# Routing and scattering tokens inside the attention steps of an adaLN mixture-of-experts block

## What was changed

The post part writes x1 and h2 into a row buffer in SBUF (`rows`, two of them), and the DRAM buffer `xh_s` is gone. A new part "route" in each step routes the tile whose post part ran in the step before: a running count per expert (`before`), two small matmuls for the rank, small operations on VectorE, ScalarE and GpSimd, and one indirect DMA from the row buffer. The tail has eight tiles in four pairs, each normed, routed and scattered by pair. The post part of tile 23 moves to the last step of the attention, and a step with only its routing follows.

```diff
-TAIL = TPB + 1
+TAIL = TPB
-GROUPS = [(0, 1)] + [(1 + 2 * k, 2) for k in range(TPB // 2)]
-LOTS = [(0, 2 * TPB), (2 * TPB, 3 * TPB), (3 * TPB, NT)]
+GROUPS = [(2 * k, 2) for k in range(TPB // 2)]
...
-    (4, 0, 1, (0,), ("late", "att", "post")),
-    (4, 0, 1, (1,), ("late",)),
+    (4, 0, 1, (0,), ("late", "att", "post", "route")),
+    (4, 0, 1, (1,), ("late", "post", "route")),
+    (4, 1, 2, (0,), ("route",)),
...
# SyncE
-                    sp.dma_start(xh_s[t][:, D:2 * D], x1[:, st.pp, :]).then_inc(post_out[st.pp], 16)
-                sp.dma_start(xh_s[t][:, 0:D], h2[:, st.pp, :]).then_inc(post_out[st.pp], 16)
...
-            with sp.Fori(1, LOTS[-1][0] // HS) as j:
-                for k in range(HS):
-                    sp.wait_ge(scattered[k], 16 * j)
-                    sp.dma_start(hs[:, k, 0:2 * D], xh_s[HS * j + k]).then_inc(hs_in[k], 16)
...
# TensorE, in a step
+                    if group == 0 and st.has("route"):
+                        pe.wait_ge(s["ranktaken"], st.of("ranktaken", 1))
...
+                    if st.has("route") and v == 1:
+                        if st.has("late"):
+                            pe.wait_ge(s["zevac"], st.of("zevac", 1))
+                        pe.wait_ge(s["picked"], st.of("picked", 1))
+                        pe.matmul(Z[:, 0:NE], tri[:, :], oh[:, 0, :], start=True, stop=False)
+                        pe.matmul(Z[:, 0:NE], ones[:, :], before[:, 0, :], start=False, stop=True).then_inc(s["ranked"], 1)
# TensorE, tail
+            pe.wait_ge(s["ranktaken"], TOTAL["ranktaken"])
             project_out(0)
             project_out(1)
+            gate_logits(0)
             project_out(2)
+            ranks(0)
+            gate_logits(1)
             project_out(3)
             ranks(1)
             gate_logits(2)
+            ranks(2)
             gate_logits(3)
+            ranks(3)
# ScalarE, in a step
+                    if st.has("route") and v == 0:
+                        act.wait_ge(s["shifted"], st.of("shifted", 1))
+                        act.activation(rb[:, 0, :], ra[:, 0, :], ACT.Exp, accum_out=r3[:, 0:1]).then_inc(s["summed"], 1)
# VectorE, behind the first norm's statistics and ahead of reduce(1)
+                if st.has("route"):
+                    tile = logits[:, bass.ds(st.tile - 1, 1), :].rearrange("p t e -> p (t e)")
+                    dve.wait_ge(auxb_free, st.n("auxb"))
+                    settle(dve, dve_passed)
+                    link(dve.tensor_reduce(r1[:, 0:1], tile, AX.X, ALU.max))
+                    dve.wait_ge(s["summed"], st.n("summed"))
+                    dve.tensor_scalar(ra[:, 0, :], tile, r1[:, 0:1], None, ALU.subtract).then_inc(s["shifted"], 1)
+                    dve.wait_ge(s["shifted"], st.of("shifted", 1))
+                    link(dve.scalar_tensor_tensor(rc[:, 0, :], ra[:, 0, :], 0.0, revj[:, :], ALU.is_ge, ALU.mult))
+                    dve.wait_ge(s["slotted"], st.n("slotted"))
+                    link(dve.tensor_reduce(r2[:, 0:1], rc[:, 0, :], AX.X, ALU.max))
+                    dve.tensor_scalar(oh[:, 0, :], rc[:, 0, :], r2[:, 0:1], None, ALU.is_equal).then_inc(s["picked"], 1)
...
# VectorE, ahead of reduce(2)
+                if st.has("route"):
+                    dve.wait_ge(s["ranked"], st.of("ranked", 1))
+                    link(dve.tensor_tensor(rc[:, 0, :], Z[:, 0:NE], oh[:, 0, :], ALU.mult))
+                    dve.tensor_reduce(rank[:, 0:1], rc[:, 0, :], AX.X, ALU.add)
+                    dve.tensor_tensor(before[:, 0, :], before[:, 0, :], oh[:, 0, :], ALU.add).then_inc(s["ranktaken"], 1)
+                    dve.wait_ge(s["summed"], st.of("summed", 1))
+                    dve.reciprocal(r4[:, 0:1], r3[:, 0:1]).then_inc(s["weighted"], 1)
# VectorE, tail
-            route_lot(0)
+            dve.wait_ge(s["slotted"], TOTAL["slotted"])
             norm_tail(0)
             norm_tail(1)
...
+            route_tail(0)
+            norm_tail(2)
+            route_tail(1)
+            norm_tail(3)
+            route_tail(2)
+            route_tail(3)
# GpSimd, behind the post part's h2
+                if st.has("route"):
+                    other = 1 - pp
+                    pool.wait_ge(s["ranktaken"], st.of("ranktaken", 1))
...
+                    pool.tensor_copy(slot_u[:, other:other + 1], r3[:, 1:2]).then_inc(s["slotted"], 1)
+                    pool.wait_ge(s["slotted"], st.of("slotted", 1))
+                    pool.wait_ge(filled, 16 * FILLS)
+                    pool.indirect_dma_start(slots_s, bass.IndirectOffsetOnAxis(slot_u[:, other:other + 1], 0), rows[:, other, :], None,
+                                            bounds_check=NE * CAP - 1, oob_is_err=False).then_inc(sent[other], 16)
```

More of the change, by code:

```diff
@@ L70 @@
     "h2": dict(post=1),
-    "dlink": dict(ln=2, post=2), "plink": dict(ln=1, post=2, proj=1),
+    "shifted": dict(route=1), "summed": dict(route=1), "picked": dict(route=1), "ranked": dict(route=1),
+    "ranktaken": dict(route=1), "weighted": dict(route=1), "slotted": dict(route=1),
+    "dlink": dict(ln=2, post=2, route=4), "plink": dict(ln=1, post=2, proj=1, route=4),
 }
@@ L228, in adaln_block @@
         logits = sb("logits", [P, NT, NE])
-        slot_u = sb("slot_u", [P, NT], U32)
-        gates = sb("gates", [P, NT])
+        slot_u = sb("slot_u", [P, 2 + TAIL], U32)
+        tri = sb("tri", [P, P])
+        ones = sb("ones", [P, P])
+        revj = sb("revj", [P, NE])
+        token = sb("token", [P, NT])
+        ra = sb("ra", [P, 2, NE])
+        rb = sb("rb", [P, 2, NE])
+        rc = sb("rc", [P, 2, NE])
+        oh = sb("oh", [P, 2, NE])
+        before = sb("before", [P, 2, NE])
+        r1, r2, r3, r4, keepm, rank = (sb(n, [P, 2]) for n in ("r1", "r2", "r3", "r4", "keepm", "rank"))
         mhalf = sb("mhalf", [P, 1])
@@ L240, in adaln_block @@
         pt = sb("pt", [P, D])
-        x1 = sb("x1", [P, 2, D])
+        rows = sb("rows", [P, 2, ROW])
+        x1, h2 = rows[:, :, D:2 * D], rows[:, :, 0:D]
         xn2 = sb("xn2", [P, D])
-        h2 = sb("h2", [P, 2, D])
         h2T = sb("h2T", [P, NC, P])
@@ L312, in adaln_block @@
         b2B = sb("b2B", [P, NW, D])
[L313 to L317, removed]
         assert top[0] <= place["hTh"]
@@ L401, in adaln_block @@
         route = sem("route")
-        tail_z0 = sem("tail_z0")
+        sent = [sem(f"sent{k}") for k in range(2)]
+        tail_marked = sem("tail_marked")
         tail_z = sem("tail_z")
@@ L414, in adaln_block @@
         tail_scattered = sem("tail_scattered")
-        route_exp0 = sem("route_exp0")
-        route_exp = sem("route_exp")
+        tail_shifted = sem("tail_shifted")
+        tail_summed = sem("tail_summed")
         onehot = sem("onehot")
@@ L499, in step @@
                     sp.dma_start(xp[:, st.pp, :], x_d[t]).then_inc(zx_in[st.pp], 16)
-                    if isinstance(st.b, int) and st.b == B:
+                    if isinstance(st.b, int) and st.b == B and st.pp == 0:
                         load_tail(st)
@@ L537, in load_slots @@
                 sp.dma_start(xb[:, pp, :, :], slots_s[bass.ds(e * CAP, CAP), :].rearrange("(i p) d -> p i d", p=P)).then_inc(xb_in[pp], 16)
-            for k in range(2):
-                sp.wait_ge(post_out[k], 48 * ((T0 + 1 - k) // 2) + ONE)
-            for k in range(HS):
[L543 to L549, removed]
-            with sp.Fori(1, LOTS[-1][0] // HS) as j:
-                for k in range(HS):
-                    sp.wait_ge(scattered[k], 16 * j)
-                    settle(sp, sp_passed)
-                    sp.dma_start(hs[:, k, 0:2 * D], xh_s[HS * j + k]).then_inc(hs_in[k], 16)
[L555 to L562, removed]
+            for k in range(NW):
+                load_expert(sp, k, k)
+            for n, (u0, size) in enumerate(GROUPS):
+                sp.wait_ge(tail_h2, n + 1)
+                sp.dma_start(out_d[T0 + u0:T0 + u0 + size].rearrange("t p d -> p t d"),
+                             th[:, u0:u0 + size, D:2 * D]).then_inc(tail_out, 16)
+            for k in range(2):
+                sp.wait_ge(post_out[k], 16 * (T0 // 2) + ONE)
+                sp.wait_ge(sent[k], 16 * (T0 // 2))
+            sp.wait_ge(tail_scattered, 16 * TAIL)
+            sp.wait_ge(tail_out, 16 * len(GROUPS))
             for k in range(NW):
@@ L598, in _ @@
             pe.wait_ge(wide_lo, 2)
+            pe.wait_ge(moe_const, 6)
             pe.wait_ge(const_in, 64)
@@ L719, in _ @@
             pe.wait_ge(s["zevac"], TOTAL["zevac"])
+            pe.wait_ge(s["ranktaken"], TOTAL["ranktaken"])
             def project_out(n):
                 u0, size = GROUPS[n]
-                pe.wait_ge(*((tail_z0, 16) if n == 0 else (tail_z, 32)))
+                pe.wait_ge(tail_z, 32)
                 for u in range(u0, u0 + size):
-                    bank = Z[:, 0:D] if u == 0 else SC[(u - 1) // 4][:, (u - 1) % 4 * D:((u - 1) % 4 + 1) * D]
+                    bank = SC[u // 4][:, u % 4 * D:(u % 4 + 1) * D]
                     for c in range(PAIRS):
```

(213 more changed lines are left out.)

53 lines of the change are left out of this document (11 added, 42 removed).

## The program it belongs to

```python
x = x + ga * attention(layernorm(x) * (1 + ca) + sa)        # 4 x 1024 x 256
h = layernorm(x) * (1 + cb) + sb
score = softmax(h @ Wg + bg); gate = max(score); idx = argmax(score)
pos = sum((cumsum(onehot(idx), 0) - 1) * onehot(idx))       # rank of the token in its expert, in token order
keep = pos < 256
buf = zeros(16, 256, 256).at[idx, pos].add(h where keep)
y = relu(buf @ W1 + b1) @ W2 + b2
x = x + gb * where(keep, y[idx, pos] * gate, 0)
```

## The kernel as it stood

| | before |
|---|---|
| time, median of 3 | 1390.43 us |
| the profiled execution's own time | 1391.48 us |
| its span in the trace | 1389.7 us |
| TensorE matmul busy | 1230.4 us (89%) |
| VectorE busy | 824.3 us (59%) |
| ScalarE busy | 573.8 us (41%) |
| GpSimd busy | 326.1 us (23%) |
| mean granted TensorE clock | 0.945 |

### One profiled run, no edit

One profiled execution on the slowest core, in us unless ns is written; L12 is line 12 of the kernel. 1 busy time (PEld: TensorE's weight loads), 2 busy tenths in 40 slices (PEclk: granted clock), 3 DMA queues, 4 the chain that ended last, 5 costly groups with the idle time before them and its releaser, 6 DMA issues.

```text
span 1389.7 us, 24022 instructions
## 1 busy us (share of the span) xinstructions
PE 1230.4 (89%) x7256; PEld 863.6 (62%) x7256; DVE 824.3 (59%) x2166; ACT 573.8 (41%) x1387; POOL 326.1 (23%) x487
## 2 busy tenths in 40 slices
PE   2588888888999999999999999999988529999995
PEld 0455555555666666666666666666656528888884
DVE  4465665666666676676767666666655623444443
ACT  0354554554555555555555554555541001111110
POOL 2221112111223333222232212212212520111111
PEclk8788999999999999999999999999998759999998
DMA  5311111111221222121222211112257852565630
GB/s 195 129 66 58 66 57 65 65 38 42 69 80 57 72 75 81 55 68 64 72 67 65 87 54 60 60 68 68 69 189 246 272 194 87 194 234 173 234 103 18
DMA packets 99118, 139.55 MB, mean 100 GB/s; under 512 B 9848, under 2 KB 71162, under 8 KB 98808
## 3 DMA queue, kind: packets, MB, share of 16 engines
q1 hardware_dynamic: 90504, 113.81, 25.1%
q10 hardware_dynamic: 4464, 16.25, 2.9%
q0 software_dynamic: 4096, 8.82, 1.6%
HBM read 94.76 MB, written 48.00 MB: 103 GB/s over the span
## 4 chain that ended last, share of the span: by engine, by line
PE 68%; issue 11%; ACT 6%; DVE 5%; DMA 4%; POOL 3%; SPq 2%; DVEq 0%; ACTq 0%; POOLq 0%
PE SC L653 16%; PE Z L671 14%; PE Z L818 8%; PE SC L792 8%; ACT E L853 5%; PE XA L625 5%; PE XA L703 4%; PE XA L635 3%; PE XB L635 3%; PE XB L625 3%; DMA xln<-in_x 2%; POOL Wvl L1347 1%; PE XB L690 1%; DMA out<-th 1%; DVE nm L1065 1%
## 5 line engine op out<-in xcount | busy, mean ns | idle before, releaser
L853 ACT ACTIVATE E<-SC,nm 128x512 f32<-128x512 f32 (+7 forms) x512 | 375.5, 740 | 425.5 <-DVE nm L1065 425.5
L1065 DVE CUSTOM_DVE_ANT_0 SC<-SC,mask 128x512 f32<-128x512 f32 (+7 forms) x512 | 376.0, 787 | 203.5 <-PE SC L653 202.4
L653 PE MATMUL SC<-XQ,XK 64*128 64x512 f32 (+3 forms) x2304 | 270.3, 367 | 56.1 <-ACT E L853 54.7
L653 PEld LDWEIGHTS SC<-XQ,XK 64*128 64x128 f32 x2304 | 187.8, 191 | 156.0 <-issue 138.9
L671 PE MATMUL Z<-E,vs 128*64 128x512 f32 (+3 forms) x1536 | 271.6, 496 | 3.0 <-DVE vs L1043 3.0
L671 PEld LDWEIGHTS Z<-E,vs 128*64 128x64 f32 x1536 | 100.4, 138 | 140.5 <-issue 127.9
L818 PE MATMUL Z<-W,hh 128*128 128x256 f32 x512 | 114.9, 383 | 2.2 <-DVE yb L1311 2.2
L792 PE MATMUL SC<-bT,W 128*128 128x256 f32 x512 | 114.5, 383 | 0.0
L818 PEld LDWEIGHTS Z<-W,hh 128*128 128x128 f32 x512 | 97.3, 192 | 15.6 <-DVE yb L1311 2.6
L792 PEld LDWEIGHTS SC<-bT,W 128*128 128x128 f32 x512 | 98.4, 192 | 13.6
L853 ACT ACTIVATION_READ_ACCUMULATOR E<-SC,nm 128x1 f32 x512 | 101.2, 198 | 0.0
(11 more groups left out here) (193 smaller groups left out, 1719.8 us busy)
## 6 DMA issues: line engine op xcount, KB each, us to landing
W<-in_w SPq DMA_DIRECT2D x32, 1024.0 KB, 8.4
z_s<-zs ACTq DMA_DIRECT2D x31, 512.0 KB, 2.6
zt<-z_s SPq DMA_DIRECT2D x24, 512.0 KB, 3.8
W<-in_wqk SPq DMA_DIRECT2D x33, 257.0 KB, 2.7
slots_s<-zt SPq DMA_DIRECT2D x16, 520.0 KB, 4.0
xb<-slots_s SPq DMA_DIRECT2D x16, 520.0 KB, 3.7
xb<-xh_s SPq DMA_DIRECT2D x24, 256.0 KB, 4.4
Wv<-in_wv SPq DMA_DIRECT2D x17, 256.0 KB, 2.7
```

Of the source, the lines that this page charges most:

```text
L653: last = pe.matmul(SC[h][:, at:at + z - a], XK[rows, ap, kp, lo:lo + P], XQ[rows, ap, qp, a:z], start=(t == 0), stop=(t == 2))
L853: act.activation(E[:, h, EOFF[kb]:EOFF[kb + 1]], SC[h][:, at:at + S - lo], ACT.Exp, bias=nm[:, h, kb:kb + 1], scale=-1.0, accum_out=rs[:, ...
L1065: dve.tensor_tensor_reduce(SC[h][:, at:at + S - lo], SC[h][:, at:at + S - lo], mask[:, 0:S - lo], 1.0, BIG, ALU.add, ALU.min, nm[:, h, kb: ...
```

## Forecast, written ahead of the run

TensorE, with hardly a gap, was taken to bound the attention, and a serial chain the stretch behind it: 1390.4 - 10 + 15 = 1395 us, 1380 to 1408 in 8 of 10 cases.

## On the chip

Slower: a run takes 0.66% more time than it did.

The changed kernel took 1397.18 us (median of 6 runs, 1394.11 to 1398.69) against 1388.24 us before in the same comparison: a ratio of 1.0066, 95% interval 1.005 to 1.0083, 8.9 us slower: small, but clear of the noise. The profiled execution has a span of 1396.4 us; that of before had 1389.7 us.

The account below looks back on a forecast made before the run.

Parts of the forecast that it names:

- stretch behind the attention: From the last weighing matmuls to the experts, 92.6 us before: reload and scatter go, a serial chain stays; 10 us gained.
- rank matmuls: Two added matmuls on TensorE in each of 24 routed attention steps: about 0.45 us net each, 11 us at most.
- delay of VectorE's second reduction: In the attention, routing operations of about 1.3 us precede it: about seven steps at 0.9 us beyond rank matmuls, 5 us.
- The strongest way to the other side: More slack in the attention (loss 6 us) and a short tail chain that saves 18 us: 1378 us.

## Afterwards

### Why the prediction was right in the outcome, and where its terms were off

The main cause of the outcome: the change shortens the stretch behind the attention by 10.5 us, but lengthens the attention by 16.9 us. Of these, 12.4 us fall in six steps, where five small routing operations on VectorE stand in front of a reduction that TensorE waits for; with just these operations moved ahead of the norm's statistics the kernel took 1384.88 us instead of 1397.18 (0.9986 of the kernel before instead of 1.0066). The other 4.4 us are 0.3 us in each of fifteen steps.

- The forecast was 10 us gained behind the attention, 15 us lost in it, 1395 us. Measured were 10.5, 16.9 and 1397.18 us. The first sum held, and its parts nearly did. The second held in part by luck: the term for the rank matmuls was far too high (11 us, where 4.4 were measured), the one for the delay on VectorE far too low (5 us, where the steps that it hits lost 12.4), and the terms were added up wrongly. Its terms, 0.45 us in each of 24 steps and 0.9 us in each of seven, give 10.8 and 6.3 us, so 17.1 and not 15.
- The stretch behind the attention. Forecast: the last tile's projection, norm, logits and routing take about 15 us before the tail can start. In the trace the tail's first projection starts 15.7 us after the last copy of `zs` (1083.23 against 1067.55). A pair's norm was put at 7 us and took 6.9 (1093.51 to 1100.4), a pair's routing at 4.5 and took 3.9 (1118.7 to 1122.6). A pair's projection was put at 7.5 us; the first took 10.15, at a granted clock of 0.71, and the next 7.00. The end of the routing was forecast at 73 us behind the last copy and came at 72.4, and the start of the experts 9.7 us behind that, where 9 were forecast. With that first projection moved into the idle time of the last tile's chain the stretch fell from 82.1 to 73.8 us, which shows that the projection, standing behind this chain, held up the experts.
- The rank matmuls. Forecast: 0.45 us in each of 24 steps, 11 us at most. This term was mis-sized: steps that lost nothing else grew by 0.3, 4.4 us over the fifteen of them. In the six slow steps TensorE was waiting anyway and they cost little: with the five VectorE operations moved ahead of the statistics these steps take as long as before, within 0.2 us, with the rank matmuls in them. Issued twice, they added 8.3 us to that kernel, 0.45 to a step without a wait. That the 0.3 us is theirs is inferred from this.
- The delay of VectorE's second reduction. Forecast: about seven steps at 0.9 us over the rank matmuls, put at 5 us. The wait was right: in the step read in detail the reduction started 1.2 us later behind the copy of `zs`, and TensorE's gap grew from 0.73 to 1.56 us. Six steps were hit, and two of them lost 1.3 us each, the delay alone, close to the 1.35 us that 0.9 and 0.45 make. The other four lost 2.3 to 2.6, and the six together 12.4 us. What was left out of the sum is what a longer gap does to TensorE's clock. In these four steps the granted clock was 1.00 to the end of a gap of 1.56 to 1.68 us, fell to 0.50 within 2 us behind it, and was back at 1.00 within 6 us; in the two steps that lost 1.3 us it stayed at 1.00. The matmuls of the next projection, 0.23 us apart at full clock, started 0.43 us apart. These four steps lost 1.1 us or more beyond the delay, some 4.6 us together. That the clock costs these 4.6 us is read from the traces: the lower clock and the larger loss stand in the same four steps, and no run parted the gap from the clock. The Trainium skill (TensorE: Matmul & The Clock Gate, What's actually happening) states that the clock has two levels, 2.4 and 1.2 GHz. The trace agrees: the slices of 1 us read 1.00 and 0.50, and a mean such as 0.71 over a longer stretch is one that holds both.
- The strongest way to the other side was put as slack in the attention, with a loss there of only 6 us, and a tail that gains 18. No run of the changed kernel showed it. But moving five operations by one place brought the attention's loss to 5.1 us and the time to 0.9986 of the kernel before (0.9971 to 1.0001): the slack was there, on VectorE, just ahead of where the change put its work. The tail's gain grew from 10.5 to 18.8 us when its first projection was issued ahead of the last tile's chain.

GpSimd's added chain (41.5 us more busy time) and the scatter inside the steps cost nothing that shows beyond the 0.3 us a step: with them in place and the VectorE operations moved, TensorE's waits in the six steps are 0.26 to 0.44 us, against 0.54 to 0.73 before.

### What to carry to other kernels

Work added to an engine that is half idle is not free because of its busy share: here it cost nothing in the steps where it stood in an idle stretch, and held up TensorE where it stood behind one. Look for what the engine waits for (here 2.7 us for x on VectorE), and put the new work in front of that wait, not behind it, where the next consumer is already waiting. When such work widens a gap of TensorE, look at the granted clock behind the gap too: here it fell in four steps of six and nearly doubled their loss. And a tail of dependent stages can gain when TensorE gets its next independent block before it waits for a long chain of small operations; here that was 8.3 us of 82.1.

### What the runs showed of the hardware

A gap of 1.6 us on TensorE that follows dense work was enough for a fall of the granted clock in some steps and not in others of the same kind: behind the gaps of 1.57 and 1.47 us that end at 547.7 and 739.1 us it stayed at 1.00, and behind those of 1.57, 1.64, 1.68 and 1.56 us that end at 419.3, 483.5, 610.8 and 675.0 it fell to 0.50 for some 3 us. The kernel with the early projection has six gaps of 1.44 to 1.58 us at the same places, and its clock fell in the same four steps and stayed in the same two. What parts the two kinds of step isn't shown. Gaps of 0.7 us and less at the same place, in the kernel before, left it at 1.00 in the five stretches read. And two fp32 matmuls of 128x16 cost a TensorE that is otherwise full 0.45 us when they are issued a second time.
